# Attention scores staged in SBUF by the running minimum, one exponential a tile, and two heads in four as byte pairs

## What was changed

VectorE's scale-and-minimum now writes its elementwise output, the scaled and negated score, as fp32 into a staging tile in SBUF (two tiles), with a zero as the second operand. It always runs as one instruction of three banks and one of the fourth; three-bank PSUM tensors alternate by tile, and the fourth bank is a single one, freed by the minimum. ScalarE adds log 255 to the minimum in an instruction of its own and makes one exponential of 2048 elements from the staging tile. Two heads in four go as byte pairs, so GpSimd splits two tiles in each group of four. The two half sums and their addition go; the spread reciprocals share the storage of `attnT`; rounded q is kept as int8.

```diff
-PAIRED = (0,)
+PAIRED = (0, 1)
...
-                    if 4 * T + u >= RING:
-                        pe.wait_ge(s_exp, released(4 * T + u - RING))
-                    nc.tensor.matmul(banks(T, u, 1), q3T[0:PARTS * HD, h, :],
+                    if u == 0:
+                        wait(pe, s_least, T - 1)
+                    if u == 3:
+                        wait(pe, s_floor, T)
+                    out = ps_last[:, :] if u == 3 else ps_most[T % 2][:, u, :]
+                    nc.tensor.matmul(out, q3T[0:PARTS * HD, h, :],
...
+                def lower(T, u, n, scores, start, out):
...
+                    return nc.vector.tensor_tensor_reduce(staged[:, T % STAGES, u * BANK:(u + n) * BANK], scores,
+                                                          zero[:, :].broadcast_to([P, n * BANK]), stats[:, t, 1, h:h + 1], start,
+                                                          ALU.add, ALU.min, out)
...
+                def most(T):
+
+                    dve.wait_ge(s_scores, scored(T, 2))
+                    wait(dve, s_exp, T - STAGES + 1)
+                    wait(dve, s_floor, T - 1)
+                    lower(T, 0, 3, ps_most[T % 2][:, :, :].rearrange("p b k -> p (b k)"), 3.0e38,
+                          least[:, T % 2:T % 2 + 1]).then_inc(s_least, 1)
+
+                def last(T):
+
+                    dve.wait_ge(s_scores, scored(T, 3))
+                    dve.wait_ge(s_least, T + 1)
                     wait(dve, s_bias, T - 1)
...
+                    lower(T, 3, 1, ps_last[:, :], least[:, T % 2:T % 2 + 1],
+                          floor[:, T % 2:T % 2 + 1]).then_inc(s_floor, 1)
...
+                def biased(T):
+
+                    act.wait_ge(s_floor, T + 1)
+                    wait(act, s_exp, T - 1)
+                    nc.scalar.activation(bias[:, T % 2:T % 2 + 1], floor[:, T % 2:T % 2 + 1], ACT.Identity,
+                                         bias=log255[:, :]).then_inc(s_bias, 1)
+
+                def exps(T):
...
+                    nc.scalar.activation(out, src, ACT.Exp, bias=bias[:, T % 2:T % 2 + 1], scale=-1.0,
+                                         accum_out=sums[:, t % 2, h:h + 1]).then_inc(s_exp, 1)
...
                 def spread(t):
 
                     pool.wait_ge(s_rtotal, t + 1)
-                    wait(pool, s_R, t)
+                    wait(pool, s_proj, t)
```

More of the change, by code:

```diff
@@ L31 @@
 U16 = mybir.dt.uint16
+I8 = mybir.dt.int8
 ALU = mybir.AluOpType
@@ L47 @@
 NG = H // GROUP
-RING = 7
+STAGES = 2
 GROUPS_KEPT = 3
@@ L455, in _ @@
                 q_divided(NT - 1)
-                nc.vector.tensor_scalar(stats[:, :, 2, :], stats[:, :, 1, :], -LN255, None, ALU.mult).then_inc(s_stat, 1)
                 q_rounded(NT - 1)
-                dve.wait_ge(s_stat, 1)
                 dve.wait_ge(s_qdiv, NT)
                 nc.vector.tensor_scalar(stats[:, :, 1, :], stats[:, :, 0, :], -1.0, None, ALU.mult).then_inc(s_stat, 1)
-                dve.wait_ge(s_stat, 2)
+                dve.wait_ge(s_stat, 1)
                 dve.wait_ge(s_qint, NT)
@@ L482, in attention @@
         sem = lambda name: ctx.enter_context(nc.semaphore(name))
-        prob = sb("prob", [P, PBUF, T], U16)
+        prob = sb("prob", [P, KEYS // 2 + (PBUF - 1) * KEYS], U16)
         probT = sb("probT", [P, GROUPS_KEPT, GROUP, NT, P], FP16)
@@ L492, in attention @@
         attnT = sb("attnT", [P, DC, P], FP32)
-        rsum = sb("rsum", [P, H, HD], FP32)
+        rsum = attnT[:, :, :].rearrange("p c t -> p (c t)").rearrange("p (h d) -> p h d", h=H)
         least = sb("least", [P, 2], FP32)
[L495 to L498, removed]
+        staged = sb("staged_scores", [P, STAGES, KEYS], FP32)
+        floor = sb("floor", [P, 2], FP32)
+        zero = sb("zero", [P, 1], FP32)
+        log255 = sb("log255", [P, 1], FP32)
+        bias = sb("bias", [P, 2], FP32)
+        sums = sb("sums", [P, 2, H], FP32)
         rtotal = sb("rtotal", [P, H], FP32)
@@ L505, in attention @@
         w_out = w_neg[:, :].bitcast(BF16)[:, 0:WC]
-        ps = ctx.enter_context(nc.psum_tensor("scores", [P, RING, BANK], FP32))
+        ps_most = [ctx.enter_context(nc.psum_tensor(f"scores_most{i}", [P, 3, BANK], FP32)) for i in range(2)]
+        ps_last = ctx.enter_context(nc.psum_tensor("scores_last", [P, BANK], FP32))
         pm = ctx.enter_context(nc.psum_tensor("misc", [P, BANK], FP32))
         pq = pm[:, :].bitcast(BF16).rearrange("p (h t) -> p h t", h=HB)
-        probh = prob[:, :, :].rearrange("p b k -> p (b k)").bitcast(FP16).rearrange("p (b k) -> p b k", b=PBUF)
         s_scores = sem("scores_ready")
-        s_least, s_bias = sem("row_least"), sem("bias_ready")
+        s_least, s_floor, s_bias, s_const = sem("row_least"), sem("row_floor"), sem("bias_ready"), sem("constants")
         s_exp = sem("exp_written")
@@ L515, in attention @@
         s_split = sem("pairs_split")
-        bytes_out = prob[:, :, :].rearrange("p b k -> p (b k)").bitcast(U8).rearrange(
-            "p (b h c r e) -> p b h c e r", b=PBUF, h=2, r=P, e=2)
         halves_out = probT[:, :, :, :, :].rearrange("p g j k q -> p (g j k q)").bitcast(U16).rearrange(
@@ L523, in attention @@
         s_pv, s_attn = sem("pv_in_psum"), sem("attn_copied")
-        s_total, s_rtotal, s_rsum = sem("softmax_sums"), sem("softmax_recips"), sem("recips_spread")
+        s_rtotal, s_rsum = sem("softmax_recips"), sem("recips_spread")
         s_R, s_attnT = sem("recip_rows_in_psum"), sem("attn_normalised")
@@ L532, in attention, with prob_at, scored @@
         s_Wp, s_bp = sem("Wp_in"), sem("bp_in")
[L534 to L553, removed]
+        def prob_at(j, n):
+            lo = 0 if j == 0 else KEYS // 2 + (j - 1) * KEYS
+            return prob[:, lo:lo + n]
+        def scored(T, u):
+            return 4 * T + u + 1
         def paired(T):
@@ L561, in pair_number @@
             return T // GROUP * len(PAIRED) + T % GROUP
[L563 to L570, removed]
         with nc.Block() as block:
@@ L581, in _ @@
                     G, j = T // GROUP, T % GROUP
-                    sp.wait_ge(s_exp, 2 * T + 2)
+                    sp.wait_ge(s_exp, T + 1)
                     if paired(T):
@@ L585, in _ @@
                         wait(sp, s_split, i - 1)
-                        sp.dma_start_transpose(wordsT[:, i % 2, :, :], prob[:, j, 0:KEYS // 2]).then_inc(s_probT[j], 16)
+                        sp.dma_start_transpose(wordsT[:, i % 2, :, :], prob_at(j, KEYS // 2)).then_inc(s_probT[j], 16)
                     else:
                         wait(sp, s_pv, G - GROUPS_KEPT + 1)
-                        sp.dma_start_transpose(probT[:, G % GROUPS_KEPT, j, :, :], probh[:, j, :]).then_inc(s_probT[j], 16)
+                        sp.dma_start_transpose(probT[:, G % GROUPS_KEPT, j, :, :], prob_at(j, KEYS).bitcast(FP16)).then_inc(s_probT[j], 16)
                     if h == 13 and t > 0:
@@ L644, in split @@
                         nc.gpsimd.tensor_copy(halves_out[:, G % GROUPS_KEPT, j, :, :, :], word_bytes[:, i % 2, :, :, :]).then_inc(s_split, 1)
+                nc.gpsimd.memset(zero[:, :], 0.0).then_inc(s_const, 1)
+                nc.gpsimd.memset(log255[:, :], LN255).then_inc(s_const, 1)
                 pool.wait_ge(s_bp, 16)
@@ L788, in totals @@
                 def totals(t):
-                    dve.wait_ge(s_exp, 2 * H * (t + 1))
+                    dve.wait_ge(s_exp, H * (t + 1))
                     wait(dve, s_rsum, t)
-                    nc.vector.tensor_reduce(total[:, :], halves[:, t % 2, :, :], axis=AX_X, op=ALU.add).then_inc(s_total, 1)
-                    dve.wait_ge(s_total, t + 1)
-                    nc.vector.reciprocal(rtotal[:, :], total[:, :]).then_inc(s_rtotal, 1)
+                    nc.vector.reciprocal(rtotal[:, :], sums[:, t % 2, :]).then_inc(s_rtotal, 1)
                 def normalise(t):
@@ L815, in moments @@
                     nc.vector.tensor_copy(x1_mv[:, t, :], mv[:, :]).then_inc(s_kept, 1)
-                def lower(T, u, n, start, out):
+                def lower(T, u, n, scores, start, out):
                     t, h = T // H, T % H
[L820 to L829, removed]
-                    wait(dve, s_bias, T - 1)
[L831 to L842, removed]
+                    return nc.vector.tensor_tensor_reduce(staged[:, T % STAGES, u * BANK:(u + n) * BANK], scores,
+                                                          zero[:, :].broadcast_to([P, n * BANK]), stats[:, t, 1, h:h + 1], start,
+                                                          ALU.add, ALU.min, out)
@@ L854, in jobs @@
                             moments(t - 1)
-                row_least(0)
+                dve.wait_ge(s_const, 2)
                 for T in range(TILES):
-                    shift(T)
+                    most(T)
+                    last(T)
                     jobs(T // H, T % H)
-                    if T + 1 < TILES:
-                        row_least(T + 1)
                 for h in range(14):
@@ L878, in scaled @@
```

(28 more changed lines are left out.)

## What the kernel has to compute

```python
q, k = fq_sym(q * scale, axis=-1), fq_sym(k, axis=-1)    # by row
v = fq_sym(v, axis=2)                                    # by channel over the keys
attn = softmax(einsum('bhqd,bhkd->bhqk', q, k))
attn = clip(round(attn / s), 0, 255) * s                 # s = row maximum / 255
x = x + einsum('bhqk,bhkd->bhqd', attn, v) @ Wp + bp
x = x + ffn(layernorm(x))                                # fp8 gated FFN, 512 -> 2048 -> 512
```

## Baseline

| | before |
|---|---|
| median of 3 runs | 1294.54 us |
| profiled execution: time, span | 1283.45 us, 1281.3 us |
| PE / DVE / ACT / POOL busy | 1042.2 / 1026.6 / 860.3 / 719.3 us |
| exponentials (L895), 512 instructions | 612.4 us |
| scale-and-minimum (L822), 585 instructions | 692.6 us |
| granted TensorE clock, mean of the span | 0.724 |
| DMA share, 260 to 1040 us | 0.90 to 0.92 |

### One profiled run, no edit

One profiled execution on the slowest core, in us unless ns is written; L12 is line 12 of the kernel. 1 busy time (PEld: TensorE's weight loads), 2 busy tenths in 40 slices (PEclk: granted clock), 3 DMA queues, 4 the chain that ended last, 5 costly groups with the idle time before them and its releaser, 6 DMA issues. The chain is left out here.

```text
span 1281.3 us, 19837 instructions
## 1 busy us (share of the span) xinstructions
PE 1042.2 (81%) x6868; PEld 422.6 (33%) x6868; DVE 1026.6 (80%) x1823; ACT 860.3 (67%) x1449; POOL 719.3 (56%) x493
## 2 busy tenths in 40 slices
PE   8999876877787877878787788877778773799997
PEld 3444431223233323323233233332323222344443
DVE  4899997888888888878888888888888881767776
ACT  1112007887778787878777777787777762788886
POOL 1221526687876878768786777878778681000000
PEclk9999995575656566565665656667666666899999
DMA  7566307998899897999888998998988984700001
GB/s 254 127 153 150 96 1 160 177 167 175 164 161 184 156 177 156 166 176 160 173 158 160 174 171 169 164 173 161 181 173 165 169 157 111 281 1 33 34 1 66
DMA packets 530963, 186.90 MB, mean 146 GB/s; under 512 B 503728, under 2 KB 510896, under 8 KB 530864
## 3 DMA queue, kind: packets, MB, share of 16 engines
q1 hardware_dynamic: 521920, 160.73, 64.9%
q0 software_dynamic: 7936, 23.08, 6.3%
q10 hardware_dynamic: 1008, 1.84, 0.4%
HBM read 45.09 MB, written 14.68 MB: 47 GB/s over the span
## 5 line engine op out<-in xcount | busy, mean ns | idle before, releaser
L895 ACT ACTIVATE prob<-scores,bias,stats 128x1024 uint16<-128x1024 f32 (+5 forms) x512 | 612.4, 1200 | 191.1 <-DVE bias L822 190.3
L723 PE MATMUL scores<-k3T,q3T 96*128 96x512 bf16 x1024 | 456.8, 557 | 184.1 <-ACT prob L895 178.5
L822 DVE CUSTOM_DVE_ANT_0 shifted_scores<-scores,stats 128x1536 uint8<-128x1536 f32 (+2 forms) x256 | 406.9, 1589 | 66.8 <-PE scores L723 65.1
L822 DVE CUSTOM_DVE_ANT_0 shifted_scores<-scores,stats,least 128x512 uint8<-128x512 f32 (+1 forms) x329 | 285.7, 868 | 70.5 <-PE scores L723 30.9
L723 PEld LDWEIGHTS scores<-k3T,q3T 96*128 96x128 bf16 x1024 | 82.5, 112 | 455.3 <-ACT prob L895 412.2
L644 POOL CAST probT<-wordsT 128x2048 uint16<-128x2048 uint8 x64 | 121.6, 1901 | 70.8 <-DMA x_scratch<-x 67.6
L683 PE MATMUL misc<-probT,vint 128*32 128x128 f16 x4096 | 130.0, 305 | 6.5 <-DMA probT<-prob 5.3
L683 PEld LDWEIGHTS misc<-probT,vint 128*32 128x32 f16 x4096 | 97.0, 137 | 105.0 <-issue 95.3
L622 POOL TENSOR_SCALAR w_sig<-w_in 128x768 f32<-128x768 f32 x32 | 89.0, 2780 | 47.6 <-DMA w_in<-in_L_ffn_w_linear_dram 46.2
L895 ACT ACTIVATION_READ_ACCUMULATOR prob<-scores,bias,stats 128x1 f32 x512 | 99.3, 194 | 0.0
L624 POOL TENSOR_SCALAR w_neg<-w_in 128x768 f32<-128x768 f32 x32 | 88.7, 2773 | 2.5
(11 more groups left out here) (108 smaller groups left out, 1303.4 us busy)
## 6 DMA issues: line engine op xcount, KB each, us to landing
w_in<-in_L_ffn_w_gating_dram POOLq DMA_DIRECT2D x32, 256.0 KB, 4.6
x_in<-in_x_dram SPq DMA_DIRECT2D x16, 256.0 KB, 2.6
cols<-in_x_columns_dram SPq DMA_DIRECT2D x4, 1024.0 KB, 5.4
xres<-in_x_dram SPq DMA_DIRECT2D x16, 256.0 KB, 5.0
w_in<-in_L_ffn_w_linear_dram POOLq DMA_DIRECT2D x32, 128.0 KB, 5.0
wg_scratch<-w_neg POOLq DMA_DIRECT2D x32, 128.0 KB, 4.1
x_scratch<-x POOLq DMA_DIRECT2D x16, 256.0 KB, 5.0
x1c<-x_scratch SPq DMA_DIRECT2D x4, 1024.0 KB, 10.7
```

What stands on the lines that cost most here:

```text
L723: nc.tensor.matmul(banks(T, u, 1), q3T[0:PARTS * HD, h, :], k3T[0:PARTS * HD, h, u * BANK:(u + 1) * BANK], start=True, stop=True).then_inc ...
L822: return nc.vector.tensor_tensor_reduce(shifted[:, at * BANK:(at + n) * BANK], banks(T, u, n), minus, stats[:, t, 1, h:h + 1], start, ALU. ...
L895: nc.scalar.activation(out, src, ACT.Exp, bias=bias[:, T % PBUF:T % PBUF + 1], scale=stats[:, t, 0, h:h + 1], accum_out=halves[:, t % 2, h ...
```

## Measured

The kernel now needs 1.7% more time.

| | before | after |
|---|---|---|
| median | 1291.88 us (4 runs, 1286.98 to 1299.72) | 1313.96 us (4 runs, 1312.8 to 1315.86) |
| ratio to before, 95% interval | | 1.0167 [1.011, 1.0223] |
| span of the profiled execution | 1281.3 us | 1311.8 us |
| first and last exponential start | 197.6, 1061.7 us | 199.4, 1082.8 us |
| first and last spreading of reciprocals | 253.2, 1063.5 us | 255.1, 1094.5 us |

The kernel became slower by 22 us in the medians. The two profiled executions differ by 30.5 us, since the one before, at 1283.45 us, was some 8 us faster than its kernel's median; so differences between the two traces come out larger than the change by about that much. The first exponential of the kernel before starts at 197.6 us, not at 210.5 us as said ahead.

A forecast was written before the change was run, and what follows sets the result against it. GpSimd was to set the end: 122 us of added casts less 89 us of fillable waits left 33 us, taken as 28 us after unsized weight and store effects; forecast 1322 us, 8 times in 10 between 1283 and 1350.

The forecast's parts named there:

- GpSimd's second cast: GpSimd, attention stage: one more cast per group of four, 64 of 1.90 us, 122 us in program order, sets the end.
- What the casts could fill: GpSimd's waits for reciprocals (31.6 us) and weights (31.5 us): 63 in 600 us, about 89 over the attention stage.
- 33 us left over: GpSimd, attention stage: 122 us of added casts less 89 us of idle time that they can fill.
- The waits that stay: GpSimd's wait for its output's store, 50.9 us from 400 to 1000 us, stays; lighter DMA load should shorten it, unsized.
- about 55 us a block: Attention stage: time of a block of 16 tiles once GpSimd's lateness reaches every engine, against 54.3 us before.
- GpSimd's lateness: TensorE's products with v wait for GpSimd's splits in the same queue as the scores, so the delay reaches every engine.
- about 3.0 us a tile: VectorE, attention stage: 1.82 and 0.81 us of instructions, estimated 0.2 us between them, 0.2 us of once-per-block work.
- 2.8: ScalarE, attention stage: one long exponential and a small bias instruction, about 2.8 us a tile, not setting the end.
- The way to 1220 us: GpSimd's store and weight waits shrink, VectorE paces 256 tiles in about 775 us; faster by over 1% given 0.17.

## Looking back

### Why the prediction was right, and which terms were off

The prediction said that GpSimd's second cast, in program order on an engine with little slack, would set the end, at 1322 us, 28 us slower; measured were 1313.96 us, 22 us slower. The main cause is as it said. With everything of the change kept but the second paired head of each group, and with it its cast, the kernel took 1262.68 us, 29 us faster than before; with the second paired head alone added to the old kernel it took 1318.86 us, 27 us slower. The 64 added casts of 1.90 us turned a gain of about 2% into a loss of 1.7%.

- **What the casts could fill.** The prediction counted GpSimd's waits for the reciprocals (31.6 us from 400 to 1000 us) and for the weights (31.5 us) as room: 89 us over the stage of the 122 us that the casts add, and 33 us left over. Both waits did vanish. In the whole run they were 51.3 and 46.2 us before; after, 1.2 us is left of the first and nothing of the second, so the room was 96 us.
- **The waits that stay** were the step that failed. The prediction let the wait for GpSimd's own store stay, shortened by an amount that it did not size, and it had no term for a wait that the new casts bring. In the whole run the store's wait fell by 27 us (67.6 to 40.9), and the wait for transposed words rose by 36 us (3.2 to 39.4). With 118 us of casts, 118 - 96 - 27 + 36 = 31 us, beside the 29 us by which 15 blocks of the two traces differ (54.02 and 55.96 us a block of 16 tiles). That the leftover came out near 33 us is in part luck: two terms without a size nearly cancel. Its "about 55 us a block" doesn't follow from its own sum either, since 54.3 us and 28 us over 16 blocks make 56.
- **Why that wait comes.** The prediction added up GpSimd's work; the block is also held by a loop. Of its 55.7 us, 43.4 us are GpSimd's order from the first group's casts to the third's. The other 12.3 us are the queue of transposes, which waits for GpSimd's casts to free one of the two buffers for byte-pair words and holds four heads' transposes ahead of the next block's first. GpSimd's own total, some 53.6 us without its wait for words, lies just beside it. With the store's wait moved out of the way alone the kernel took 1313.21 us: the loop still held it. With the second rounding of weights moved out of the loop alone it took 1320.26 us, since in that order GpSimd's total is 56.45 us a block, with a longer wait for the store (4.0 us) and a wait of 1.7 us between casts that now follow one another. With both moves it took 1257.19 us.
- **How it reaches the others.** The prediction said that TensorE's products with v, in the same queue as the scores, would hand GpSimd's lateness on. The trace shows it once a block: TensorE waited for the cast 78.1 us in 600, 11 times, and VectorE 103.1 us for the scores behind it. It missed a second way: the queue of transposes waited for casts 200.4 us of the same 600. What each way costs the other engines was not separated.
- **The other engines** were mis-sized, off the path. VectorE was put at about 3.0 us a tile; undisturbed it took 2.69 (minima read at 606.49, 609.18 and 611.88 us). ScalarE was put at 2.8; its three instructions take 0.29 + 2.00 + 0.19 = 2.48 us. That neither set the end was right. It doesn't follow that the change offers more than the prediction thought: the fastest kernel of the runs, at 1257.19 us, stays well above the 1220 us that it gave for VectorE as the pace.
- **The way to 1220 us**, by GpSimd's waits shrinking until VectorE set the pace, was not open: with those waits nearly gone (the kernel of 1257.19 us) GpSimd was still busy for 94% of the window, at 52.32 us a block, where 16 tiles of 3.0 us would be 48.

That VectorE now writes 4 bytes a score into SBUF, where GpSimd works too, cost GpSimd nothing: its cast took 1901 ns before and 1899 ns after. This agrees with the Trainium skill, "SBUF — State Buffer", section "Who interferes with whom", by which a VectorE instruction with at most one SBUF input, outside its 2-port modes, doesn't contend with GpSimd; the minimum reads its scores from PSUM and of its two inputs has only the zeros in SBUF.

### What to carry to other kernels

Price an added instruction on the engine that runs it in program order: its time, less the waits on that engine that it can fill, plus the waits that it brings, is what is left over, even where that engine shows 56% busy and the change relieves all the others. Look for the buffers that it frees as well, and for the queue that waits for them. A wait on the slowest engine is only worth removing if it lies on the limit that binds; with a loop and a serial total of nearly the same length, removing a part of one shows nothing, or lengthens the other, and here two edits that gave nothing each (1313.21 and 1320.26 us) gave 57 us together. And test the halves of a combined change one at a time: the slower result held a part worth 29 us.

### What the runs showed that was not expected

- Two kernels with the same GpSimd work in the same order, with the second rounding behind the third group's casts in both, lie 63 us apart (1320.26 and 1257.19 us) by the place of one wait, that for the store; in the changed kernel's own order moving that wait gave less than 1 us, and moving the rounding alone cost 6 us.
- The wait for the store depends on what else runs: in 600 us it was 50.9 us before, 29.2 us after the change (DMA share 0.90 and 0.75), and 75.9 us in the staged kernel with one cast (0.94). How much of it is DMA load and how much is where it falls in the order was not tried.
- One exponential of 2048 elements from SBUF took 2.00 us, and two of 1024 from PSUM 2 x 1.20 us; a bias instruction on one element a partition took 0.29 us of the 0.40 us that this saves.
